# Softmax division of a four-head quad: token-major through transposes, or feature-major behind a product with a permuted identity

## What was changed

The second half of a quad's hand-over is done without leaving the feature-major layout. A constant, `spreader`, is the identity with its columns permuted. One fp32 product with it takes o_nat to a PSUM tile whose rows 0 to 63 are the outputs of the four heads and whose rows 64 to 127 are, row for row, the sums that belong to them. VectorE inverts the lower 64 rows, all 256 tokens wide, and multiplies the upper rows by them straight into oT. Both transposes of a quad, the token-major buffers and ScalarE's copy to oT are gone. The two halves of bank 7 are used in turn. The wait of a quad's product for the oT of the quad before it stays.

```diff
-        inv_sum = sb("inv_sum", [128, QUADS, TILES, 4])
-        o_tok = sb("o_tok", [128, QUADS, TILES, 4 * HD])
+        spreader = sb("spreader", [128, 128])
+        o_inv = sb("o_inv", [64, QUADS, TOK])
...
+                if l == 0:
+                    g_.tensor_copy(spreader[:, :].rearrange("p (h e d) -> p h e d", h=2, e=4),
+                                   ident.rearrange("p (e h d) -> p h e d", e=4, h=2)).then_inc(spreader_ready, 1)
+                    pool.wait_ge(spreader_ready, 1)
...
-            def reciprocals(l, j):
-                need(dve, "z_mm", l, j + 1)
-                v.reciprocal(inv_sum[:, j, :, :], bank[7][:, 0:TOK].rearrange("p (t e n) -> p t e n", t=TILES, e=4)[:, :, :, HD])\
-                    .then_inc(S["inv_sum"], 1)
-
-            def divide(l, j):
-                need(dve, "inv_sum", l, j + 1)
-                v.tensor_tensor(o_tok[:, j, :, :].rearrange("p t (e c) -> p t e c", e=4),
-                                bank[7][:, 0:TOK].rearrange("p (t e n) -> p t e n", t=TILES, e=4)[:, :, :, 0:HD],
-                                inv_sum[:, j, :, :].unsqueeze(3).to_broadcast([128, TILES, 4, HD]), ALU.mult).then_inc(S["o_tok"], 1)
+            def invert(l, j):
+                need(dve, "spread", l, j + 1)
+                v.reciprocal(o_inv[:, j, :], bank[7][64:128, TOK * (j % 2):TOK * (j % 2) + TOK]).then_inc(S["inverse"], 1)
+
+            def place_o(l, j):
+                need(dve, "inverse", l, j + 1)
+                rows = 64 * (j % 2)
+                v.tensor_tensor(oT[rows:rows + 64, j // 2, :], bank[7][0:64, TOK * (j % 2):TOK * (j % 2) + TOK], o_inv[:, j, :], ALU.mult)\
+                    .then_inc(S["oT"], 1)
...
-            def place_o(l, j):
-                need(act, "oT_mm", l, j + 1)
-                rows = 64 * (j % 2)
-                s.activation(oT[rows:rows + 64, j // 2, :], bank[7][0:64, TOK:2 * TOK], ACT.Copy).then_inc(S["oT"], 1)
...
-            def transpose_o(l, j):
+            def spread_o(l, j):
+
                 need(pe, "o_copy", l, j + 1)
                 need(pe, "oT", l, j)
-                for t in range(TILES):
-                    last = t_.transpose(bank[7][:, 128 * t:128 * t + 128], o_nat[:, j, 128 * t:128 * t + 128], ident[:, :])
-                last.then_inc(S["z_mm"], 1)
-
-            def transpose_out(l, j):
-                need(pe, "o_tok", l, j + 1)
-                for t in range(TILES):
-                    last = t_.transpose(bank[7][0:64, TOK + 128 * t:TOK + 128 * t + 128], o_tok[:, j, t, :], ident[:, :])
-                last.then_inc(S["oT_mm"], 1)
+                pe.wait_ge(spreader_ready, 1)
+                at = TOK * (j % 2)
+                t_.matmul(bank[7][:, at:at + TOK], spreader[:, :], o_nat[:, j, :], start=True, stop=True)\
+                    .then_inc(S["spread"], 1)
...
-                        if U in (4, UNITS) and t == 3:
-                            transpose_out(l, quad(U) - 2)
                         if cut(U) and 3 <= U and t == 1:
-                            transpose_o(l, quad(U) - 1)
+                            spread_o(l, quad(U) - 1)
...
                         if U == UNITS + 2 and t == 0:
-                            transpose_out(l, QUADS - 1)
                             project_out(l, 1)
```

More of the change, by code:

```diff
@@ L214, in build @@
                    s_mm=18, max=18, mt_mm=UNITS, neg=UNITS, st_mm=15, exp=15, pv=UNITS, o_copy=3,
-                   z_mm=3, inv_sum=3, o_tok=3, oT_mm=3, oT=3, proj=2, x1=2, x2=2, x2_mm=4, x2_dve=2, x2_act=2,
+                   spread=3, inverse=3, oT=3, proj=2, x1=2, x2=2, x2_mm=4, x2_dve=2, x2_act=2,
                    up=MC, gelu=MC, down=2,
@@ L221, in build @@
         preset = sem("preset")
+        spreader_ready = sem("spreader_ready")
         darkened = sem("darkened")
@@ L584, in _ @@
                         if cut(U) and 3 <= U and t == 1:
-                            reciprocals(l, quad(U) - 1)
-                            divide(l, quad(U) - 1)
+                            invert(l, quad(U) - 1)
+                            place_o(l, quad(U) - 1)
                 for t in range(TILES):
@@ L827, in _ @@
                             copy_o(l, quad(U) - 1)
-                        if cut(U) == 0 and 4 <= U and t == 3:
-                            place_o(l, quad(U) - 2)
                 warm(ACT.Gelu)
```

## The computation

```python
attn = jnp.einsum('bqc,bkc->bqk', q * scale, k)          # 12 heads of 16 features, 14 x 14 windows
attn = (attn.reshape(-1, WS, WS, WS, WS) + rel_h[:, :, :, :, None] + rel_w[:, :, :, None, :]).reshape(-1, N, N)
attn = jax.nn.softmax(attn, axis=-1)
out = jnp.einsum('bqk,bkc->bqc', attn, v)
...
out = out.reshape(bw, WS, WS, DIM) @ proj_w + proj_b
x = shortcut + out
```

## Baseline

| | before |
|---|---|
| time, median of 2 runs | 116.04 us (115.92 to 116.16) |
| time of the profiled execution | 116.86 us |
| its span, slowest core | 115.0 us |
| PE busy | 103.5 us (90%) |
| DVE busy | 56.9 us (49%) |
| ACT busy | 67.9 us (59%) |
| share of the chain that ended last: PE, DVE, ACT | 80%, 8%, 6% |
| granted TensorE clock, mean of the slowest core | 1.000 of full speed |

### Its profile

One profiled execution on the slowest core, in us unless ns is written; L12 is line 12 of the kernel. 1 busy time (PEld: TensorE's weight loads), 2 busy tenths in 40 slices (PEclk: granted clock), 3 DMA queues, 4 the chain that ended last, 5 costly groups with the idle time before them and its releaser, 6 DMA issues.

```text
span 115.0 us, 2814 instructions; the slowest of 8 cores (113.8 to 115.0 us)
## 1 busy us (share of the span) xinstructions
PE 103.5 (90%) x1078; PEld 84.1 (73%) x1078; DVE 56.9 (49%) x167; ACT 67.9 (59%) x170; POOL 39.5 (34%) x77
## 2 busy tenths in 40 slices
PE   6989997999999899998799998699989999998770
PEld 4667885886877668896677777586858789986660
DVE  5676677886701370026363988561118401147462
ACT  3769689796994552456676179669646341045710
POOL 7784999600138174002099970000003000000000
PEclk9999999999999999999999999999999999999999
DMA  3722566635999971000045783000000000000002
GB/s 87 168 55 68 157 191 204 205 108 128 400 391 340 324 271 46 0 0 0 0 130 175 192 217 84 0 0 6 0 0 0 0 6 0 0 3 0 6 0 68
DMA packets 6643, 11.59 MB, mean 101 GB/s; under 512 B 1462, under 2 KB 4990, under 8 KB 6502
## 3 DMA queue, kind: packets, MB, share of 16 engines
q1 hardware_dynamic: 5264, 8.76, 24.1%
q0 software_dynamic: 1280, 2.53, 7.7%
q10 hardware_dynamic: 86, 0.12, 0.4%
HBM read 6.65 MB, written 0.20 MB: 59 GB/s over the span
## 4 chain that ended last, share of the span: by engine, by line
PE 80%; DVE 8%; ACT 6%; issue 3%; DVEq 0%; ACTq 0%
PE bank L1077 9%; PE bank L1010 8%; PE bank L1085 7%; PE bank L1027 6%; PE bank L983 5%; PE bank L944 5%; PE bank L1093 4%; PE bank L980 3%; PE bank L924 3%; PE bank L955 3%; PE bank L1098 3%; PE bank L1066 3%; DVE neg_max L517 3%; PE bank L1041 2%; PE bank L1216 2%
## 5 line engine op out<-in xcount | busy, mean ns | idle before, releaser
L517 DVE TENSOR_REDUCE neg_max<-bank 98x2 f32<-98x392 f32 (+1 forms) x36 | 20.4, 603 | 6.8 <-PE bank L983 5.2
L742 ACT ACTIVATE PT<-bank 98x392 f32<-98x392 f32 (+1 forms) x30 | 14.4, 511 | 3.3 <-PE bank L1010 2.8
L388 POOL TENSOR_TENSOR rstd<-veps,half_pow 128x1 f32<-128x1 f32 x8 | 4.4, 555 | 30.8 <-DVE veps L472 30.8
L1010 PE MATMUL bank<-q_aug,k_aug 127*98 127x196 f32 (+1 forms) x96 | 14.5, 270 | 0.0
L1010 PEld LDWEIGHTS bank<-q_aug,k_aug 127*98 127x98 f32 (+1 forms) x96 | 11.7, 178 | 0.8 <-ACT PT L742 0.6
L1077 PE MATMUL bank<-yT,w_up 128*128 128x256 f32 (+1 forms) x48 | 10.9, 381 | 0.5 <-DVE yT L533 0.5
L983 PE MATMUL bank<-k_aug,q_aug 127*98 127x196 f32 x48 | 9.1, 288 | 2.1 <-issue 1.1
L1077 PEld LDWEIGHTS bank<-yT,w_up 128*128 128x128 f32 (+1 forms) x48 | 8.9, 189 | 2.2 <-DVE yT L533 1.0
L983 PEld LDWEIGHTS bank<-k_aug,q_aug 127*98 127x98 f32 x48 | 5.9, 163 | 4.8 <-DVE neg_max L517 2.9
L770 ACT ACTIVATE hidden<-bank 128x256 f32<-128x256 f32 x12 | 4.6, 384 | 7.3 <-PE bank L1077 7.3
L291 POOL DMA_DIRECT2D q_aug<-st x12 | 6.6, 554 | 5.2 <-DVE st L499 5.2
(11 more groups left out here) (124 smaller groups left out, 199.4 us busy)
## 6 DMA issues: line engine op xcount, KB each, us to landing
w_up<-in_w_up SPq DMA_DIRECT2D x2, 768.0 KB, 9.0
w_down<-in_w_down SPq DMA_DIRECT2D x2, 576.0 KB, 9.9
w_mix<-in_w_mix SPq DMA_DIRECT2D x1, 1032.0 KB, 15.2
k_aug<-st POOLq DMA_DIRECT2D x16, 64.0 KB, 2.4
q_aug<-st SPq DMA_DIRECT2D x12, 64.0 KB, 2.4
q_aug<-st POOLq DMA_DIRECT2D x12, 64.0 KB, 2.3
q_aug<-st_r SPq DMA_DIRECT2D x12, 56.0 KB
q_aug<-st_r POOLq DMA_DIRECT2D x12, 56.0 KB, 2.3
```

The costliest lines, as they stand in the source:

```text
L517: v.tensor_reduce(dst, src.rearrange("p (r m) -> p r m", r=2), AX.X, ALU.max, negate=True).then_inc(S["max"], 1)
L742: s.activation(PT[0:rows, p % PT_SLOTS, 0:m], bank[P2_BANK[p % 3]][0:rows, 0:m], ACT.Exp).then_inc(S["exp"], 1)
L1010: last = t_.matmul(b[0:keys, at:at + m], of(k_aug, j)[0:ROWS, e, c + keys * k:c + keys * k + keys], of(q_aug, j)[0:ROWS, e, c:c + m], star ...
```

## A guess before measuring

The bound was the last two quads' chain through VectorE and oT into the output projection: 1.4 us later per layer, 2.8 us in two layers, plus 0.2 us for clock, little back from ScalarE, giving 119.0 us, range 117.2 to 121.2.

## Timing with the edit

Change in run time: +5.4%.

The changed kernel took 123.63 us (median of 11 runs, 121.97 to 130.21) against 116.44 us before (median of 10 runs). The ratio is 1.0536, with a 95% interval of 1.0496 to 1.0577: 5.4% slower. The ratio leaves disturbed executions out, so it is smaller than the quotient of the two medians. It stands for about 6.2 us.

What follows compares the result with a forecast made beforehand.

Steps and rivals of the forecast that it cites:

- The direction: Whole kernel: slower by over 2% given a chance of 0.70, within 2% 0.26, faster by over 2% 0.04.
- the longer hand-over: Attention to output projection, each layer: last projection starts at 40.4 instead of 38.98, 1.4 us later; 2.8 us in two layers.
- the price of the clock: TensorE nearly idle about 2 us more per layer before the projection may cost granted clock; 0.2 us added in all.
- The reciprocal: VectorE, per quad: inverting 256 elements per partition instead of 8 takes 1.8 to 2.2 us, entered as 2.1.
- The product with the permuted identity: TensorE, per quad: one 256-column product replaces a transpose pair of 0.44 us at about the same cost, 0.4 us.
- The serial chain: Last two quads: quad 2's product waits for quad 1's oT at 37.3; product 0.4, reciprocal 2.1, multiply 0.42, three handovers follow.
- Quad 1's product moved up: Hand-over, layer 0: with a transpose pair ahead gone, quad 1's product starts at about 34.3 instead of 34.62.
- The strongest way to the other side: VectorE reciprocal streams like the multiply, 0.47 us; projection starts 0.8 us earlier per layer, time 114.4 us; no separate chance given.

## Review

### Why the prediction was wrong

The direction and the longer hand-over were right, the price of the clock was not: 119.0 us were predicted, with a range up to 121.2, and the kernel took 123.63 us, with a ratio to the kernel before of 1.0536, about 6.2 us. The main cause is VectorE's reciprocal, which grew from 8 to 256 elements per partition and from 0.21 to 1.76 us. Some 3.0 us come from the longer hand-over itself, and some 3.2 us from the granted clock, which fell in 21 of 32 cores, nearly always after TensorE had stood idle behind that reciprocal as far as the profiled execution shows (six of its seven falls).

- **The reciprocal.** It was priced at 1.8 to 2.2 us from the 208 ns of the 8-element one, went into the sum as 2.1, and measured 1.76. With the reciprocals alone turned into copies of the same shape (0.43 us), the kernel came back to 1.002 times the time before. So the wide reciprocal accounts for the loss, both directly and through the idle time it leaves. The Trainium skill, "VectorE: DVE Perf Modes", section "First, the fixed hardware budget", says that VectorE's reciprocal is an iterative divide with a repeat count of 8. The trace agrees that it costs several times as much as a multiply: 1759 ns against 416 for the same 64 x 256 values. An estimate of one cycle per repeat at the 0.96 GHz that the Trainium skill gives in "Trainium Architecture — The Big Picture", section "The five engines, in one table", would make 8.3 ns per element; the measured slope, (1759 - 208) / 248 = 6.3 ns per element, is below it, and the measurement decides.
- **The product with the permuted identity.** It was taken to cost as much as the pair of transposes. It costs more: 0.51 us of the chain against 0.28 in the steady part, and 0.68 against 0.41 for the last quad. For each late quad this error (0.3 us) and the reciprocal's overestimate (2.1 instead of 1.76) nearly cancel, so that the good size of the hand-over is in part luck.
- **The serial chain.** It was foreseen that quad 2's product waits for quad 1's result and that both reciprocals follow each other, for 2.8 us in two layers. Measured from quad 0 to the MLP, in a core that kept its clock: 13.73 instead of 12.22 us in layer 0 and 13.70 instead of 12.25 in layer 1, 3.0 us. With that wait removed through another bank, cores at full clock got 1.5 us shorter and the kernel was still slower than before, with a ratio of 1.0405. Quad 1's product moved up by 0.13 us, where 0.3 had been foreseen.
- **The granted clock: the step that failed.** The prediction saw TensorE idle for about 2 us more per layer and added 0.2 us for it, a term with no row behind it. The idle time was about right: TensorE stood for 0.49 and 1.65 us where it had stood for 0.47, 1.7 us more. But it cost about 3.2 us. After TensorE had stood for 1.65 us, some cores dropped from 2.4 to 1.2 GHz for 3 to 4 us, and one such fall made the stretch from quad 2's product to the MLP 1.35 us longer. With dummy products put into the idle time and nothing else changed, all cores kept their clock and the time fell to 119.48 us (2.6% above before), half a microsecond from the predicted 119.0. And the kernel before with one long reciprocal ahead of the last quad, in the old layout, lost its clock likewise (10 of 16 cores) and took 124.28 us. So the missing 3 us follow the idle time, not the new layout.
- **The slowest of eight.** Which cores fall varies from execution to execution: in the four compared executions of the changed kernel 11 of 32 cores kept at least 0.99 (median span 117.0 us), 9 were at about 0.986 (median 118.9) and 12 lower (119.0 to 121.2). The prediction reasoned about one core, but the metric takes the maximum of eight: in all four the slowest core had a mean clock of 0.958 or 0.972, and 0.972 stood for two falls in the profiled one. The Trainium skill, "TensorE: Matmul & The Clock Gate", section "What's actually happening", says that the gate has only two rates and that its observation runs free of the kernel's own start. The trace agrees with the first (1.00 and 0.50, with mixtures only in stretches that hold the change), and the second fits what the cores did, with the same gap of 1.65 us and a fall in one core and none in another, though no run here tests it by itself.

The strongest way to the other side, a reciprocal that streams like the multiply (0.47 us), would have made the late path shorter, as foreseen: with 0.43 us per copy the cores at full clock took 113.1 us instead of 113.9. But the device time did not follow (ratio 1.002), and why it did not is open.

### What to carry to other kernels

Before moving a division from a narrow layout to a wide one, count the elements per partition of the reciprocal: here 8 became 256, and the cost went from 0.21 to 1.76 us in the one place where nothing could hide it. An idle TensorE in front of dense work has a second price; read the granted clock of every core, not the mean, since a program on eight cores pays for the unluckiest. Dummy products in the gap gave back 2.7% here, at no cost in the hand-over, and they also serve as a test that separates the clock from the critical path.

### What the runs showed of the hardware that was not expected

- An fp32 reciprocal costs 6.3 ns per element per partition on top of its fixed part (8 elements 208 ns, 256 elements 1759 ns), and an 8-element one right behind another took only 0.14 us. A copy of the same 64 x 256 values from the same bank took 0.43 us, a multiply 0.42.
- One fp32 product of 128 x 256 streams for 0.51 us where two fp32 transposes of 128 x 128, with the same columns in sum, stream for 0.28. The groups by form record the six products as 12 matmuls of 419 ns:

```profile
L1034 PE MATMUL bank<-o_nat,spreader 128*128 128x256 f32 x12 | 4.1, 419 | 1.0 <-issue 1.0
```

- The falls behind the hand-over came when TensorE was busy again, so the dense work behind the gap paid: in the profiled execution of the changed kernel 0.2 to 1.5 us after TensorE had resumed, and 0.5 us after it in a core of the old layout with the slow reciprocal, which then stayed at half clock from 39.9 to 46.8 us. It is no rule: at the end of the program the clock also fell while TensorE stood, in core 1 of the kernel before at about 113.4 us, 1.9 us after its last product, where it costs nothing (length, busy us of PE, PEld, DVE, ACT and POOL, granted clock, DMA share, GB/s):

```profile
112.00:113.00 1.00, 0.00 (x0) 0.00 (x0) 0.00 (x0) 0.00 (x0) 0.00 (x0) 1.00 0.39 126
113.00:114.00 1.00, 0.00 (x0) 0.00 (x0) 0.00 (x0) 0.00 (x0) 0.00 (x0) 0.71 0.22 71
```

- One fall remains open: core 5 of the changed kernel fell at 73.7 us, behind an idle time of 0.77 us in layer 1, away from the hand-over. Core 7 of the kernel before had one of 0.86 us at the same place without falling. With the dummies in place none of the 24 cores compared fell, but nothing here shows why.
